# Token sums on VectorE, and the first mixed pair prepared one chunk sooner, in a fused feed-forward, attention, feed-forward kernel

## The diff under test

The two adds that put the tokens together again from high and low part (`whole`) go from GpSimd to VectorE, at the end of chunks 0 and 1. Mixing and splitting the tokens moves from chunks 2 and 3 to chunk 1, the weight sums of the first pair from chunk 3 to 2, the split of its first sums from chunks 4 (high) and 5 (low) to 3, and the second sums and panel 7 from chunk 5 to 4. On ScalarE the panels of chunk c are now split before the tokens or sums of the same chunk.

```diff
--- before.py
+++ after.py
@@ -51,7 +51,7 @@
 
 
 FFN1_START = [("gu", 0), ("gu", 1), ("gu", 2), ("d", 0)]
-FFN1_STEP = {0: [("gu", 3)], 1: [("gu", 4), ("d", 1)], 2: [("gu", 5)], 3: [("gu", 6), ("d", 2)], 5: [("gu", 7)],
+FFN1_STEP = {0: [("gu", 3)], 1: [("gu", 4), ("d", 1)], 2: [("gu", 5)], 3: [("gu", 6), ("d", 2)], 4: [("gu", 7)],
              6: [("gu", 8), ("gu", 9), ("d", 3)], 8: [("gu", 10), ("gu", 11), ("d", 4)],
              10: [("d", 5), ("gu", 12), ("gu", 13), ("k", 0), ("d", 6), ("q", 0, 0), ("q", 0, 1)],
              12: [("v", 0), ("o", 0, 0)], 13: [("o", 0, 1)]}
@@ -488,12 +488,6 @@
             rstd_of(2, 1)
             rstd_of(3, 1)
 
-            def whole(n, out):
-                tokens = slice(2 * P * n, 2 * P * (n + 1))
-                pool.wait_ge(n_hi_done, rows_to(2 * n + 1))
-                pool.wait_ge(n_lo_done, rows_to(2 * n + 1))
-                pool.tensor_tensor(out[:, :, :], f(n_hi[:, :, tokens]), f(n_lo[:, :, tokens]), ALU.add).then_inc(n_full, 1)
-
             def s12_low(pair):
                 b = WINO.index(pair) % 2
                 pool.wait_ge(sums_high_done, made_before(pair, 2) + 1)
@@ -506,9 +500,7 @@
                     if panel == ("gu", 2 * WINO[1]):
                         pool.wait_ge(t_low_done, 2)
                     low(panel)
-                if c < 2:
-                    whole(c, (n_early, n_late)[c])
-                elif c == 5:
+                if c == 3:
                     s12_low(WINO[0])
                 elif c // 2 + 1 in WINO[1:] and c % 2 == 0:
                     s12_low(c // 2 + 1)
@@ -720,13 +712,13 @@
                     mix_unit(c // 2, FFN1_STEP[c])
                 elif c in PLAIN:
                     ffn_step(c)
-                    if c == 3:
-                        tokens_high()
-                    elif c == 4:
-                        sums_high(WINO[0], 0)
                     for panel in FFN1_STEP.get(c, []):
                         high(panel)
-                    if c == 5:
+                    if c == 1:
+                        tokens_high()
+                    elif c == 3:
+                        sums_high(WINO[0], 0)
+                    elif c == 4:
                         sums_high(WINO[0], 1)
             act.activation(table_warm[:, 1:2], half_power[:, 0:1], ACT.Exp).then_inc(table_loaded, 1)
 
@@ -886,6 +878,12 @@
                 dve.tensor_tensor(s4_lo[b][:, :, :, :], s4[:, :, :, :], f(s4_hi[b][:, :, :, :]),
                                   ALU.subtract).then_inc(s4_low_done, 1)
 
+            def whole(n, out):
+                tokens = slice(2 * P * n, 2 * P * (n + 1))
+                dve.wait_ge(n_hi_done, rows_to(2 * n + 1))
+                dve.wait_ge(n_lo_done, rows_to(2 * n + 1))
+                dve.tensor_tensor(out[:, :, :], f(n_hi[:, :, tokens]), f(n_lo[:, :, tokens]), ALU.add).then_inc(n_full, 1)
+
             def mix_tokens():
                 b11, b21 = n_early[:, 0:2, :], n_early[:, 2:, :]
                 b12, b22 = n_late[:, 0:2, :], n_late[:, 2:, :]
@@ -1046,12 +1044,14 @@
                     mix_unit(c // 2)
                 elif c in PLAIN:
                     ffn_step(c)
-                if c == 2:
+                if c < 2:
+                    whole(c, (n_early, n_late)[c])
+                if c == 1:
                     mix_tokens()
-                elif c == 3:
                     tokens_low()
+                elif c == 2:
                     sums(WINO[0])
-                elif c == 5:
+                elif c == 4:
                     low(("gu", 2 * WINO[0] + 1))
                     s4_low(WINO[0])
 
```

## What the kernel has to compute

```python
x = hidden_states                                    # (2, 512, 512)
x = x + 0.5 * ffn(layernorm(x), ln_w, gate_w, up_w, down_w)
x = x + attn(layernorm(x), w_qkv, w_o)               # 32 heads, 8 key heads, causal, distance bias
x = x + 0.5 * ffn(layernorm(x), ln_w, gate_w, up_w, down_w)

def ffn(x, ln_w, gate_w, up_w, down_w):              # inner width 1792
    nx = x * rsqrt(mean(x * x) + 1e-5) * ln_w
    return (silu(nx @ gate_w.T) * (nx @ up_w.T)) @ down_w.T
```

## Where the time went without the edit

| | before |
|---|---|
| median of 3 runs | 295.92 us |
| profiled execution | 295.88 us, span 294.2 us |
| TensorE matmul busy | 287.7 us (98%) |
| VectorE busy | 173.4 us (59%) |
| ScalarE busy | 175.2 us (60%) |
| GpSimd busy | 157.1 us (53%) |
| TensorE's share of the chain that ended last | 79% |
| granted TensorE clock of the cores | 0.999 to 1.0 |

### One profiled run, no edit

One profiled execution on the slowest core, in us unless ns is written; L12 is line 12 of the kernel. 1 busy time (PEld: TensorE's weight loads), 2 busy tenths in 40 slices (PEclk: granted clock), 3 DMA queues, 4 the chain that ended last, 5 costly groups with the idle time before them and its releaser, 6 DMA issues.

```text
span 294.2 us, 4426 instructions; the slowest of 8 cores (293.1 to 294.2 us)
## 1 busy us (share of the span) xinstructions
PE 287.7 (98%) x1650; PEld 251.7 (86%) x1650; DVE 173.4 (59%) x329; ACT 175.2 (60%) x345; POOL 157.1 (53%) x87
## 2 busy tenths in 40 slices
PE   7999999999999999999999999999999999999996
PEld 7888888789999988879889898898989898878885
DVE  4774389798391553783453665474535548357763
ACT  2467224565746545445885877747865858686641
POOL 3546937333323566536395397715956183479400
PEclk9999999999999999999999999999999999999999
DMA  7966330424323646503164548370856347247901
GB/s 154 303 223 207 104 119 1 143 76 141 130 86 91 195 139 215 146 2 89 58 193 129 178 120 251 134 214 16 245 169 172 118 146 213 72 150 219 316 30 36
DMA packets 12261, 42.23 MB, mean 144 GB/s; under 512 B 1360, under 2 KB 1616, under 8 KB 12240
## 3 DMA queue, kind: packets, MB, share of 16 engines
q1 hardware_dynamic: 12240, 41.95, 46.7%
HBM read 41.68 MB, written 0.26 MB: 143 GB/s over the span
## 4 chain that ended last, share of the span: by engine, by line
PE 79%; DVE 6%; POOL 5%; DMA 3%; issue 3%; ACT 2%; SPq 1%; ACTq 0%; POOLq 0%
PE bank L1162 16%; PE bank L1163 16%; PE bank L1164 16%; PE bank L1264 3%; PE bank L1265 3%; PE bank L1266 3%; DMA x_others<-x_dram 3%; PE bank L1387 3%; PE bank L1422 3%; PE bank L1423 2%; PE bank L1427 2%; POOL gu_lo L471 2%; PE bank L1402 1%; PE bank L1410 1%; PE bank L1346 1%
## 5 line engine op out<-in xcount | busy, mean ns | idle before, releaser
L471 POOL TENSOR_TENSOR wq_lo<-raw,wq_hi 128x1024 fp32r<-128x1024 f32 x15 | 36.3, 2435 | 34.5 <-ACT wq_hi L574 27.7
L471 POOL TENSOR_TENSOR gu_lo<-raw,gu_hi 128x1024 fp32r<-128x1024 f32 x12 | 31.2, 2613 | 14.6 <-ACT gu_hi L574 14.6
L1162 PE MATMUL bank<-d_hi,h_hi 128*128 128x512 f32 (+1 forms) x72 | 28.3, 393 | 0.0
L1163 PE MATMUL bank<-d_lo,h_hi 128*128 128x512 f32 (+1 forms) x72 | 27.7, 385 | 0.0
L1164 PE MATMUL bank<-d_hi,h_lo 128*128 128x512 f32 (+1 forms) x72 | 27.6, 384 | 0.0
L683 ACT ACTIVATE scores<-scores,neg_max 128x512 f32<-128x512 f32 (+3 forms) x32 | 17.7, 557 | 6.3 <-DVE neg_max L983 6.2
L983 DVE CUSTOM_DVE_ANT_0 scores<-bank,dist 128x512 f32<-128x512 f32 (+3 forms) x32 | 14.4, 486 | 11.5 <-PE bank L1164 11.5
L1162 PE MATMUL bank<-n_hi,gu_hi 128*128 128x512 f32 (+1 forms) x56 | 21.0, 374 | 0.0
L1163 PE MATMUL bank<-n_lo,gu_hi 128*128 128x512 f32 (+1 forms) x56 | 21.0, 374 | 0.0
L1164 PE MATMUL bank<-n_hi,gu_lo 128*128 128x512 f32 (+1 forms) x56 | 20.9, 374 | 0.0
L1000 DVE TENSOR_TENSOR pt_lo<-bank,pt_hi 128x512 fp32r<-128x512 f32 (+2 forms) x24 | 13.2, 554 | 13.1 <-ACT pt_hi L692 12.8
(11 more groups left out here) (241 smaller groups left out, 927.4 us busy)
## 6 DMA issues: line engine op xcount, KB each, us to landing
raw<-w_gu_dram SPq DMA_DIRECT2D x23, 512.0 KB, 4.2
raw<-w_q_dram SPq DMA_DIRECT2D x16, 512.0 KB, 3.8
raw<-w_o_dram SPq DMA_DIRECT2D x16, 512.0 KB, 4.3
raw<-w_d_dram SPq DMA_DIRECT2D x13, 512.0 KB, 4.6
raw<-w_k_dram SPq DMA_DIRECT2D x4, 512.0 KB, 4.4
raw<-w_v_dram SPq DMA_DIRECT2D x4, 512.0 KB, 3.3
x_others<-x_dram SPq DMA_DIRECT2D x3, 256.0 KB, 6.8
raw<-w_gu_dram SPq DMA_DIRECT2D x2, 256.0 KB, 5.7
```

Source lines behind the costliest of these rows:

```text
L471: pool.tensor_tensor(lo, raw[w % RING][:, :], f(hi), ALU.subtract).then_inc(low_pool_done, 1)
L1162: pe.matmul(dst, w_hi, m_hi, start=first, stop=False)
L1163: pe.matmul(dst, w_hi, m_lo, start=False, stop=False)
```

## Timing with the edit

About level: a run takes 0.33% less time than it did.

The changed kernel takes 294.84 us (median of 14 runs) against 295.91 us (14 runs) of the kernel before: a ratio of 0.9967, 95% interval 0.9957 to 0.9976, about 1.0 us less. Four of the 14 runs before and one of the changed kernel fell into a second, slower state of the chip (over 314 us) and are left out of the ratio. The changed kernel is faster by a third of a per cent, well within 2%. The profiled executions took 294.91 and 295.88 us, with spans of 293.2 and 294.2 us, and every core had a granted clock of 1.0.

What follows compares the result with a forecast made beforehand. The prediction took TensorE to bound the kernel where the change acts: 295.9 us less the 1.4 us wait gives 294.5, shaded to 294.4 us, with 293.6 to 295.8 us for 8 in 10.

Steps and rivals of the forecast that it cites:

- The right stall: First feed-forward stage: the sixth product of the first block-product pair waits 1.4 us for ScalarE's copy of one bank.
- the change frees ScalarE of two operations just ahead of the copy: ScalarE, before the copy: high parts of panel 7 (1.04 us) and fourth weight sum (0.61 us) move away, ending its lateness.
- taking the two additions from GpSimd costs and gives TensorE nothing: Two additions move from GpSimd to VectorE, about 1.4 us each there; no gain for TensorE.
- the whole 1.4 us goes: TensorE's wait at the sixth product: all 1.4 us comes off the path.
- The further 0.1 us: Shading of the sum from 294.5 to 294.4 us, because both repeats of the kernel before lie close.
- 3.5 us of slack lie ahead of chunk 4: VectorE's chunk 2 product ready near 36 us, chunk 4's first matmul at 39.49: 3.5 us left, no new stall.
- the route named as the strongest way to a slower kernel: Three VectorE operations before chunk 2's product take 2.87, not 0.69 us: chunk 4 3.1 us late, about 297.6 us; no chance given.
- TensorE bounds the kernel there: Where the change acts, TensorE sets the kernel's time, with only one stall of 1.4 us beyond the start.
- the panels were in when the weight sums wanted them: VectorE's gap after chunk 2: weight sums land there and their panels should be in by then; no size given.

## Review

### Why the prediction was right in the sum and wrong in steps of its working

The forecast was 294.4 us; the changed kernel took 294.84 us against 295.91 us (ratio 0.9967, 0.9957 to 0.9976), inside the range of 293.6 to 295.8 us. The right stall was named. What frees it, what remains of it and what the change costs were each told wrongly.

**The main cause.** Before, TensorE waited 1.37 us in the first pair of chunks made by block products, ahead of its sixth product, for a copy on ScalarE. After, it waits 0.31 us, and from 20 us to the end no other wait on TensorE came or grew. The copy was late because a chain of mixing ran late. GpSimd ended its second token add at 37.3 us. VectorE then mixed tokens and weights almost without a break and reached chunk 4's gated product only at 53.44 us. ScalarE, idle 6.5 us for it, took chunk 5's silu at 55.63 us, where after the change it could at 53.43. The kernel before, core 4:

```profile
34.88 2.38 POOL L495 TENSOR_TENSOR n_late<-n_hi,n_lo 128x1024 f32<-128x1024 f32 x1
53.44 0.68 DVE L859 TENSOR_TENSOR hf_pair<-bank,silu_pair 128x512 f32<-128x512 f32 x1
54.15 0.62 ACT L596 CAST h_hi<-hf_pair 128x512 fp32r<-128x512 f32 x1 [6.51 <-DVE hf_pair L859]
55.63 0.59 ACT L594 ACTIVATE silu_pair<-bank 128x512 f32<-128x512 f32 x1
59.47 0.36 PE L1264 MATMUL bank<-t_hi,s_hi 128*128 128x256 f32 x1 [1.37 <-ACT bank L617]
```

The change makes the adds on VectorE and starts this chain in chunk 1. With that early mixing alone, and weight panel 7 and the second weight sums split as late as before, the kernel took 294.54 us and had no such wait at all. That is the number that shows the cause.

**That the change frees ScalarE of two operations just ahead of the copy: moving them gave nothing.** The prediction took the 1.65 us of work that stood directly ahead of the copy for the whole reason of its delay. With only that work, and VectorE's matching low parts, moved one chunk earlier, the kernel took 299.79 us, 3.9 us slower than before: ScalarE's part now stood ahead of chunk 5's silu, VectorE's ahead of chunk 5's gated product, and the copy came 2.1 us later. With everything moved except that work, the gain was there. So that the sum came near the measured time is in this step luck: the wait went by the early mixing, which the prediction counted only as a price. The 1.65 us did lie between ScalarE's last input and the copy; whether the copy put ahead of them, with nothing else changed, would gain as much is not shown.

**That taking the two additions from GpSimd costs and gives TensorE nothing: wrong.** With everything changed but the two adds left on GpSimd, the kernel took 299.75 us, 4.9 us more than the changed kernel. VectorE idled 9.35 us for the second add, and TensorE waited 2.9 us at the start of chunk 4. TensorE gained by the add coming sooner; what GpSimd's relief alone is worth was not measured.

**That the whole 1.4 us goes: mis-sized, 1.06 us went.** The remaining 0.31 us came from a step that was priced at nothing: VectorE's low part of panel 7 now lay beside a GpSimd subtraction and took 3.42 us, ending 1.08 us after GpSimd's, so chunk 5's product, its high part and the copy behind it were late. With GpSimd made to start behind it, it took 1.21 us and the wait was gone (294.41 us). The further 0.1 us that the prediction took off its sum of 294.5 had no row behind it. The Trainium skill, "SBUF — State Buffer", section "Who interferes with whom", has a VectorE instruction with two inputs in SBUF contend with a GpSimd instruction that reads SBUF, the later one standing still until the first is done. This trace agrees: three long VectorE operations of the changed kernel, each with two inputs in SBUF (3.42, 2.77 and 3.42 us) ended 1.09, 0.55 and 1.08 us after a GpSimd one.

**That 3.5 us of slack lie ahead of chunk 4: mis-sized, 0.3 us at most was left.** The estimate had chunk 2's gated product ready near 36 us. It ended at 39.34 us (38.66 + 0.68), and chunk 4 began at 39.63. The second add took 3.42 us where 1.4 were counted, the first mix 2.77 where 0.7 were, chunk 1's low part 1.53 where 1.13 were: 4.5 us more, less some 1.4 us for the first add, which fitted into a gap ahead of 25.5 us. So the route named as the strongest way to a slower kernel, VectorE's operations stretched ahead of chunk 2's product, did happen and took 3.3 us of the slack. The range held because the slack was just enough, not because the slack was known.

**What held.** TensorE bounds the kernel there, its stall at the copy was the one that the change could reach, the panels were in when the weight sums wanted them (VectorE began them at 40.64 us with no wait for a transfer), and the gain of the stage lasted to the end of the kernel.

### What to carry to other kernels

Where an engine is late, follow its timeline back to where it last idled, and look at what it idled for; moving the work next to the late operation to an earlier place can put it in front of something that matters more. When work goes to VectorE, price every operation with two SBUF inputs at its own time plus what is left of a GpSimd operation beside it, and read the slack of the next consumer by that price. Cheap repair, if the order allows it: let the GpSimd operation with slack start behind VectorE's. Here TensorE's 0.31 us wait went with it, but the kernel's time did not move clear of noise.

### What the runs showed of the hardware that was not expected

- A stall of TensorE of some 3 us can cost more than itself. After 1.37 us of waiting in the kernel before, the granted clock of the next 6 us was 1.00. After 3.45 us of waiting, with panel 7 and the second sums alone split sooner, it was 0.50 over the next 6 us, and matmuls of 256 columns took 0.41 us instead of 0.28; that added about 2.1 us to a wait that itself had grown by 2.1 us. With the token adds left on GpSimd all eight cores waited 2.9 us at the start of chunk 4; six of them lost clock behind it (0.72 over 42 to 48 us on the slowest) and had spans of 296.3 to 297.6 us, two kept 1.00 and had 296.0 and 295.3 us.
- The collision of the two engines works on both: GpSimd's low part of a down-projection panel (d_lo, 128x1024) took 3.38 us beside VectorE's stretched operations and 2.39 us with the token adds on GpSimd, where VectorE idled meanwhile.
